# Eight resident image tiles in the spectral passes, and two image steps of the mix asked for before the last tile is done

## The chip, the cores and the metric

The kernel runs on one core of one Trainium2 chip. The metric is device time in microseconds (us) of one execution; a kernel's time is the median over its runs.

## The reference, cut to what matters

A batch of 8 images x, each with 64 channels and 192 x 192 pixels in fp32, goes through one block. With `rfft2` and `irfft2` over the image axes and 32 x 32 kept modes:

```python
h = group_norm(x, gn1)                              # per image and group of 8 channels: mean, variance
h = irfft2(two_layer_mlp(rfft2(h)[:32, :32])) + h   # the AFNO step
h = h + x
residual = h
feats = gelu(conv1x1(group_norm(h, gn2), fe))
shared = sum(gelu(conv1x1(feats, shared_w[s])) / 2 for s in range(2))
gate_w = top-4 softmax weights of a small MLP on feats.mean(pixels)   # 4 of 16 experts for each image
out = shared + sum(gelu(conv1x1(feats, expert_w[e])) * gate_w[e]) + residual
```

The whole of x is read twice: the first group norm needs the mean and the mean square of a whole image, and the modes need every pixel, before the first pixel of h can be written.

## The kernel before, in words

Every engine's order is written out by hand, with semaphores between the engines. The program has two stages.

**Spectral passes.** An image is read in 8 tiles, one for each group of channels (NG = 8). A tile is 128 partitions of four channels by three image rows each, 2304 columns (XT), 1.18 MB, and is loaded by SP with two DMAs (`tiles`, L357). TensorE takes it through the first half of the transform (`f1`, L453), ScalarE copies the product out (L673), TensorE turns it (`turn`, L463), and ScalarE writes it to its place (L681). VectorE squares the same tile and sums the squares (`squares`, L847); of this only the sum counts, and the squared values go to a scratch area that nothing reads. After the eighth tile of an image, TensorE runs the second half of the transform (`modes`, L532), and the short chain on the modes (L544 to L586) is spread between the tiles of the next image. So there are eight passes of tiles: image 0 alone, then seven passes of a hardware loop in which image b's modes and image b+1's tiles run together, and then the modes of image 7 alone, which is where the second stage starts. GpSimd stores the modes of each image in DRAM.

Tiles sit in `big_h`, a buffer of 20480 columns of 4 bytes. The kernel before has four slots (SLOTS = 4) in its columns 0 to 9216, and two areas for the squares behind them, up to column 13824. SP asks for tile t when both f1 and the squares of tile t - 4 are done: it waits on `s_f1` and `s_square` at L350 to L353 (the trace puts both waits at L329). After 24 tiles SP also asks for the modes of image 0, kept in columns 18432 to 20480 until VectorE puts them in order (L881).

**Mix.** `big_h` then holds h as two halves of 10240 columns, a ring of ten steps of 1024 columns in each half. An image has nine steps. Image step n of image 0 is loaded with two DMAs into columns 1024 n to 1024 (n + 1) of both halves (`load_x`, L376). VectorE scales it and adds the inverse transform (`image`, L856), which comes from TensorE: `round_of_g` (L481) builds g in `g_all` from the modes in eight rounds, and `srows` (L493) multiplies it out. Then `fe` (L505) and its Gelu (L691) make the features, and the convolutions of the two shared and four chosen experts (L623), their Gelu (L745) and the sums (L1006) fill the rest of the time.

Around the change SP's queue reads: the last tile; wait until f1 and squares of all 64 tiles are done (L373, L374); step 0; wait until all eight rounds of g are done (the line at n == 1); steps 1 and 2; and from step 3 on one step for each two that VectorE has written. `g_all` is written first by ScalarE in those rounds (L686).

Of the kernel before, what the change touches and what calls it, by code (L numbers as in the profile page):

```python
# [13 lines left out]
B, C, H, W = 8, 64, 192, 192  # L14
# [15 lines left out]
CG = 8  # L30
NG = C // CG
YR = 3
YP = H // YR
XT = CG // 2 * YR * W
SLOTS = 4


QROW = HH // 2
# [6 lines left out]
STEPS = Q2 // STEP  # L45
# [9 lines left out]
OPEN = 16  # L55
# [156 lines left out]
def build(nc, d, out):  # L212
    ctx = ExitStack()
    with ctx:
# [3 lines left out]
        def sem(name):  # L218
            return ctx.enter_context(nc.semaphore(name))
# [4 lines left out]
        big_h = sb("big_h", [P, 2 * RING * STEP])  # L224
        big_f = sb("big_f", [P, HW2])
        g_all = sb("g_all", [P, HH, C])
# [43 lines left out]


        xt = [big_h[:, s * XT:(s + 1) * XT].rearrange("p (j u r x) -> p u j r x", u=2, j=2, r=YR) for s in range(SLOTS)]
        sq = [big_h[:, (SLOTS + n) * XT:(SLOTS + n + 1) * XT].rearrange("p (c n) -> p c n", c=CG // 2) for n in range(2)]
        tt = big_f[0:HH, 0:2 * KR * C].rearrange("p (h k c) -> p h k c", h=2, k=KR)
        o = 2 * KR * C

# [10 lines left out]

        s_xt = [sem(f"xt_loaded{s}") for s in range(SLOTS)]
        s_mst, s_ml, s_m0 = sem("modes_stored"), sem("modes_loaded"), sem("first_modes_in_order")
        s_f1, s_t, s_tr, s_tt = sem("f1_done"), sem("t_written"), sem("t_turned"), sem("turned_written")  # L290
        s_square = sem("squared")
# [40 lines left out]
        def _(sp):  # L332
# [17 lines left out]
            def tiles(r):  # L350
                for s in range(SLOTS):
                    sp.wait_ge(s_f1, OPEN + r * SLOTS + s - SLOTS + 1)
                    alone(sp)  # L353
# [35 lines left out]
            def store_halves(b, n):  # L389

                sp.wait_ge(s_store[n % SSEMS], 16 * OPEN + (b * STEPS + n) // SSEMS * 32)
                for c in range(2):
                    sp.wait_ge(s_add, OPEN + b * BLOCKS + last_block(n) + 1 + c)
                    for p, rows in enumerate(halves):
                        sp.dma_start(out_c[b, p, :, :, n * STEP + c * BANK:n * STEP + (c + 1) * BANK],
                                     h_q[rows, :, pair_cols(b, 2 * n + c)]).then_inc(s_store[n % SSEMS], 16)

            sp.wait_ge(s_f1, OPEN + B * NG)
            sp.wait_ge(s_square, OPEN + B * NG)
            for n in range(STEPS):  # L400
                if n == 1:
                    sp.wait_ge(s_g, ROUNDS)
                if n >= 3:
                    sp.wait_ge(s_h, OPEN + 2 * (n - 3) + 1)
                load_x(0, n)
# [30 lines left out]
        def _(pe):  # L436
# [7 lines left out]
            def f1(b, q):  # L444

                s = q % SLOTS
                pe.wait_ge(s_xt[s], (b * 2 + q // SLOTS + 1) * 32)
                pe.wait_ge(s_t, OPEN + b * NG + q)
                alone(pe)
                for r in range(YR):  # L450
                    for u, to in enumerate(halves):
                        for k, rows in enumerate(halves):
                            i = mm(ps[to, k, 0:2 * W], con["by"][rows, r * KR:(r + 1) * KR], xt[s][rows, u, :, r, :],  # L453
                                   start=(r == 0), stop=(r == YR - 1))
                i.then_inc(s_f1, 1)
# [175 lines left out]
            for m in range(B * BLOCKS):  # L631
                b, i, _, _ = kind(m)
# [181 lines left out]
        def _(dve):  # L814
# [24 lines left out]
            def squares(b, q):  # L839

                s = q % SLOTS
                dve.wait_ge(s_xt[s], (b * 2 + q // SLOTS + 1) * 32)
                dve.wait_ge(s_square, OPEN + b * NG + q - 1)
                for c in range(CG // 2):
                    n = q * (CG // 2) + c
                    xv = big_h[:, s * XT + c * YR * W:s * XT + (c + 1) * YR * W]
                    i = v.tensor_tensor_reduce(out=sq[q % 2][:, c, :], in0=xv, in1=xv, scale=1.0,  # L847
                                               scalar=0.0, op0=MUL, op1=ADD, accum_out=sq_cg[:, n:n + 1])
                i.then_inc(s_square, 1)
# [117 lines left out]
            for w in ("w1", "w2"):  # L967
                q = par[w][C:P, 0:C]
# [75 lines left out]
            for m in range(B * BLOCKS):  # L1044
                b, i, _, _ = kind(m)
# [28 lines left out]
```

## Time and profile before

| | us |
|---|---|
| median of 3 runs | 1640.79 (1637.06 to 1641.95) |
| the profiled execution's own time | 1642.26 |
| its span, first to last instruction | 1640.6 |
| PE busy in the span | 1501.0 (91%) |
| DVE busy | 1456.7 (89%) |
| ACT busy | 1295.0 (79%) |
| mean granted TensorE clock | 0.985 |

PE is TensorE, DVE VectorE, ACT ScalarE, POOL GpSimd, SP the engine whose queue asks for the loads and stores. The times in the views are microseconds from the span's start. Busy shares are sums over stages with different limits, so each stage is read by its own waits. In a row of a timeline the bracket at the end is the idle time of that engine just before, and what ended it; "issue" there means that the profile shows nothing that the engine waited for. The granted clock is in parts of 2.4 GHz: 0.5 is the 1.2 GHz level. A DMA share of 1 means that the sixteen DMA engines had packets in hand all the time.

### The profile page before, as it was taken

The page shows a single profiled execution, that of the slowest core. Times are in us where ns is not written, and L with a number is a line of the kernel's source. Part 1 is how long each engine was busy: PE and PEld are TensorE (multiplying, and loading weights), DVE is VectorE, ACT ScalarE, POOL GpSimd, SP SyncE. Part 2 cuts the span into 40 slices and gives each one's busy share as a digit, 9 for nine tenths or more (in the row PEclk, how much of TensorE's full clock was granted, in tenths as well). Part 3 has the DMA queues.
Part 4 walks back from the last instruction along what each step waited for, and adds up shares of the span by engine and source line. Part 5 has one row for each costly group of instructions (what it writes and reads, how often), then busy time and mean ns, then how long its engine had stood idle before and what let it go on. Part 6 is the DMA issues. An engine that isn't in the chain of part 4 may idle for free.

```text
span 1640.6 us, 43496 instructions
## 1 busy us (share of the span) xinstructions
PE 1501.0 (91%) x18000; PEld 635.5 (39%) x18000; DVE 1456.7 (89%) x1533; ACT 1295.0 (79%) x1487; POOL 81.9 (5%) x91
## 2 busy tenths in 40 slices
PE   4799999999899999999999999999999999999897
PEld 2354555445443343333333433333333334333211
DVE  3577777776699998999999999989999999999998
ACT  2244544444599999899999999998999999999997
POOL 2000000000010001000100100010001001000100
PEclk9899999999999999999999999999999999999999
DMA  9999999994925762676278357636761783576034
GB/s 203 194 219 240 227 223 232 213 220 112 202 27 130 194 155 44 166 175 125 52 186 218 42 129 188 160 47 156 173 136 42 195 206 53 125 183 160 4 104 128
DMA packets 202956, 245.55 MB, mean 150 GB/s; under 512 B 129800, under 2 KB 131152, under 8 KB 202800
## 3 DMA queue, kind: packets, MB, share of 16 engines
q1 hardware_dynamic: 200064, 236.15, 63.0%
q0 software_dynamic: 2736, 7.15, 1.4%
q8 instruction: 119, 1.95, 0.5%
q14 instruction: 37, 0.30, 0.1%
HBM read 161.46 MB, written 81.79 MB: 148 GB/s over the span
## 4 chain that ended last, share of the span: by engine, by line
PE 52%; issue 20%; ACT 20%; DVE 3%; DMA 2%; POOL 1%; SPq 0%; POOLq 0%; DVEq 0%; ACTq 0%; PEldq 0%
PE ps L623 33%; ACT y_buf L745 18%; PE ps L493 8%; PE ps L505 7%; DMA big_h<-x 2%; PE ps L481 1%; DVE big_h L1006 1%; PE ps L453 1%; ACT g_all L686 1%; ACT big_f L691 1%; DVE big_h L847 0%; PE ps L463 0%; PE ps L532 0%; PE ps L559 0%; SPq L357 0%
## 5 line engine op out<-in xcount | busy, mean ns | idle before, releaser
L745 ACT ACTIVATE y_buf<-ps,w_sel 128x1024 f32<-128x1024 f32 x576 | 621.2, 1114 | 67.4 <-PE ps L623 67.4
L1006 DVE SCALAR_TENSOR_TENSOR big_h<-y_buf,gate,big_h 128x2048 f32<-128x2048 f32 x287 | 664.4, 2345 | 4.5 <-ACT y_buf L745 2.4
L623 PE MATMUL ps<-big_f,w_sel 64*64 64x512 f32 x4608 | 597.7, 606 | 50.6 <-ACT y_buf L745 50.6
L1006 DVE SCALAR_TENSOR_TENSOR big_h<-y_buf,big_h 128x2048 f32<-128x2048 f32 x144 | 326.8, 2287 | 8.6 <-ACT y_buf L745 5.7
L745 ACT ACTIVATE y_buf<-ps,w_cols 128x1024 f32<-128x1024 f32 x288 | 312.5, 1113 | 21.2 <-PE ps L623 20.9
L623 PE MATMUL ps<-big_f,w_sh 64*64 64x512 f32 x2304 | 301.7, 602 | 17.0 <-ACT y_buf L745 16.9
L623 PEld LDWEIGHTS ps<-big_f,w_sel 64*64 64x64 f32 x4608 | 136.0, 132 | 410.0 <-ACT y_buf L745 303.2
L847 DVE CUSTOM_DVE_ANT_0 big_h<-big_h 128x576 f32<-128x576 f32 x256 | 177.9, 754 | 40.7 <-DMA big_h<-x 35.8
L856 DVE SCALAR_TENSOR_TENSOR big_h<-big_h,alpha,ps 128x1024 f32<-128x1024 f32 x144 | 183.3, 1273 | 14.5 <-PE ps L493 14.5
L691 ACT ACTIVATE big_f<-ps,febias 128x1024 f32<-128x1024 f32 x144 | 159.5, 1107 | 17.0 <-PE ps L505 17.0
L493 PEld LDWEIGHTS ps<-c_ix,g_all 64*64 64x64 f32 x3840 | 137.5, 134 | 81.9 <-issue 75.9
L453 PE MATMUL ps<-big_h,c_by 64*64 64x384 f32 x1536 | 145.6, 511 | 25.8 <-DMA big_h<-x 25.7
L505 PE MATMUL ps<-big_h,fe_b 64*64 64x512 f32 x1152 | 153.0, 592 | 6.5 <-DVE big_h L856 4.3
L493 PE MATMUL ps<-c_ix,g_all 64*64 64x192 f32 (+2 forms) x3840 | 154.8, 292 | 0.5 <-ACT big_f L691 0.5
L673 ACT ACTIVATE big_f<-ps 128x768 f32<-128x768 f32 x64 | 51.9, 812 | 122.4 <-PE ps L453 122.0
L623 PEld LDWEIGHTS ps<-big_f,w_sh 64*64 64x64 f32 x2304 | 78.7, 132 | 152.1 <-issue 148.8
L453 PEld LDWEIGHTS ps<-big_h,c_by 64*64 64x64 f32 x1536 | 58.0, 137 | 90.9 <-issue 79.3
L681 ACT ACTIVATE big_f<-ps 96x512 f32<-96x512 f32 x128 | 69.0, 588 | 18.9 <-PE ps L463 18.3
L532 PE MATMUL ps<-big_f,c_bx 96*64 96x512 f32 x256 | 70.2, 710 | 14.2 <-ACT big_f L681 9.4
L505 PEld LDWEIGHTS ps<-big_h,fe_b 64*64 64x64 f32 x1152 | 46.0, 133 | 81.8 <-issue 74.9
L463 PE MATMUL ps<-c_eye,big_f 128*96 128x128 f32 x512 | 68.8, 277 | 4.6 <-ACT big_f L681 4.6
L808 POOL TENSOR_TENSOR gt<-twos,gt 128x1 f32<-128x1 f32 x8 | 20.2, 2522 | 1042.5 <-DVE gt L1016 1042.5
(142 smaller groups left out, 696.9 us busy)
## 6 DMA issues: line engine op xcount, KB each, us to landing
big_h<-x SPq DMA_DIRECT2D x128, 576.0 KB, 9.9
big_h<-x SPq DMA_DIRECT2D x144, 512.0 KB, 7.6
out<-big_h SPq DMA_DIRECT2D x142, 512.0 KB, 6.0
modes_scratch<-big_f POOLq DMA_DIRECT2D x16, 256.0 KB, 6.8
big_h<-modes_scratch SPq DMA_DIRECT2D x64, 64.0 KB, 3.4
big_h<-modes_scratch SPq DMA_DIRECT2D x112, 32.0 KB, 3.4
modes_scratch<-big_f POOLq DMA_DIRECT2D x16, 128.0 KB, 7.0
w_sel<-p_experts SPq DMA_DIRECT2D x32, 32.5 KB, 1.8
```

What stands on the lines that cost most here:

```text
L453: i = mm(ps[to, k, 0:2 * W], con["by"][rows, r * KR:(r + 1) * KR], xt[s][rows, u, :, r, :], start=(r == 0), stop=(r == YR - 1))
L463: i = nc.tensor.transpose(ps[0:HH, 2 + xc, c * P:(c + 1) * P], t_sb[q % 2][:, c, xc * HH:(xc + 1) * HH], con["eye"][:, :])
L493: i = mm(ps[to, bank + q, at:at + width], g_all[k, p * QROW + y, :], con["ix"][k, x:x + width], start=True, stop=True)
L505: i = mm(ps[to, bank + p, :], fe_b[k, :], h_q[k, q, pair_cols(b, v)], start=True, stop=True)
L532: i = mm(ps[kh * KR:(kh + 1) * KR, 4 + bank, :], con["bx"][:, (xc * 2 + ri) * KR:(xc * 2 + ri + 1) * KR], tt_k[:, xc, ri, k:k + 8, :], sta ...
L623: i = mm(ps[to, 2 * c + q, :], w[rows, :], big_f[rows, v * PAIR + p * BANK:v * PAIR + (p + 1) * BANK], start=True, stop=True)
L681: i = a(dst, src, ACT.Copy)
L691: a(big_f[:, v * PAIR:(v + 1) * PAIR].rearrange("p (a n) -> p a n", a=2), ps[:, bank:bank + 2, :], ACT.Gelu, bias=febias[:, b:b + 1], accu ...
L745: a(y_buf[m % YBUFS][:, :, c, :], ps[:, 2 * c:2 * c + 2, :], ACT.Gelu, bias=bias).then_inc(s_gelu, 1)
L847: i = v.tensor_tensor_reduce(out=sq[q % 2][:, c, :], in0=xv, in1=xv, scale=1.0, scalar=0.0, op0=MUL, op1=ADD, accum_out=sq_cg[:, n:n + 1])
L856: stt(hv, hv, alpha[:, b:b + 1], ps[:, bank:bank + 2, :], MUL, ADD).then_inc(s_h, 1)
L1006: stt(hv, y_buf[m % YBUFS].rearrange("p q j n -> p q (j n)"), 0.5 if i < SBLOCKS else gate[:, k:k + 1], hv, MUL, ADD)\
```

## The change

The change sets SLOTS to NG, eight, so that each of an image's eight tiles has its own slot, in columns 0 to 18432 of `big_h`. The two areas for the squares move to the start of `g_all`. Tile t is now asked for when tile t - 8 is done, and the two waits on a loaded tile count once per image. At the end SP waits until all but the last two tiles are done by f1 and squares, asks for steps 0 and 1 of image 0 (their columns lie in the slots of tiles 0, 4 and 5), waits for the last two tiles, and then, after the eight rounds of g, asks for step 2.

```diff
--- before.py
+++ after.py
@@ -32,7 +32,7 @@
 YR = 3
 YP = H // YR
 XT = CG // 2 * YR * W
-SLOTS = 4
+SLOTS = NG
 
 
 QROW = HH // 2
@@ -270,7 +270,7 @@
 
 
         xt = [big_h[:, s * XT:(s + 1) * XT].rearrange("p (j u r x) -> p u j r x", u=2, j=2, r=YR) for s in range(SLOTS)]
-        sq = [big_h[:, (SLOTS + n) * XT:(SLOTS + n + 1) * XT].rearrange("p (c n) -> p c n", c=CG // 2) for n in range(2)]
+        sq = [g_all[:, :, :].rearrange("p a c -> p (a c)")[:, n * XT:(n + 1) * XT].rearrange("p (c n) -> p c n", c=CG // 2) for n in range(2)]
         tt = big_f[0:HH, 0:2 * KR * C].rearrange("p (h k c) -> p h k c", h=2, k=KR)
         o = 2 * KR * C
 
@@ -395,10 +395,14 @@
                         sp.dma_start(out_c[b, p, :, :, n * STEP + c * BANK:n * STEP + (c + 1) * BANK],
                                      h_q[rows, :, pair_cols(b, 2 * n + c)]).then_inc(s_store[n % SSEMS], 16)
 
+            for done in (s_f1, s_square):
+                sp.wait_ge(done, OPEN + B * NG - 2)
+            for n in range(2):
+                load_x(0, n)
             sp.wait_ge(s_f1, OPEN + B * NG)
             sp.wait_ge(s_square, OPEN + B * NG)
-            for n in range(STEPS):
-                if n == 1:
+            for n in range(2, STEPS):
+                if n == 2:
                     sp.wait_ge(s_g, ROUNDS)
                 if n >= 3:
                     sp.wait_ge(s_h, OPEN + 2 * (n - 3) + 1)
@@ -444,7 +448,7 @@
             def f1(b, q):
 
                 s = q % SLOTS
-                pe.wait_ge(s_xt[s], (b * 2 + q // SLOTS + 1) * 32)
+                pe.wait_ge(s_xt[s], (b + 1) * 32)
                 pe.wait_ge(s_t, OPEN + b * NG + q)
                 alone(pe)
                 for r in range(YR):
@@ -839,7 +843,7 @@
             def squares(b, q):
 
                 s = q % SLOTS
-                dve.wait_ge(s_xt[s], (b * 2 + q // SLOTS + 1) * 32)
+                dve.wait_ge(s_xt[s], (b + 1) * 32)
                 dve.wait_ge(s_square, OPEN + b * NG + q - 1)
                 for c in range(CG // 2):
                     n = q * (CG // 2) + c
```

On SP at the end of the tile loop the queue before reads as follows (`squared` and `f1_done` are the waits for tiles, `g_done` that for the rounds of g, `h_written` counts VectorE's image steps):

```order
L369 REGISTER_ALU
L369 COMPARE_AND_BRANCH
L376 DMA big_h<-x 64x2x1024 [waits x_loaded0,squared,f1_done]
L376 DMA big_h<-x 64x2x1024
L376 DMA big_h<-x 64x2x1024 [waits x_loaded1,g_done]
L376 DMA big_h<-x 64x2x1024
L376 DMA big_h<-x 64x2x1024 [waits x_loaded2]
L376 DMA big_h<-x 64x2x1024
L376 DMA big_h<-x 64x2x1024 [waits x_loaded0,h_written]
L376 DMA big_h<-x 64x2x1024
```

and in the changed kernel:

```order
L369 REGISTER_ALU
L369 COMPARE_AND_BRANCH
L376 DMA big_h<-x 64x2x1024 [waits x_loaded0,squared,f1_done]
L376 DMA big_h<-x 64x2x1024
L376 DMA big_h<-x 64x2x1024 [waits x_loaded1]
L376 DMA big_h<-x 64x2x1024
L376 DMA big_h<-x 64x2x1024 [waits g_done,x_loaded2,squared,f1_done]
L376 DMA big_h<-x 64x2x1024
L376 DMA big_h<-x 64x2x1024 [waits x_loaded0,h_written]
L376 DMA big_h<-x 64x2x1024
```

The first four DMAs, steps 0 and 1, now stand ahead of the wait for g, and a second wait on tiles stands with it ahead of step 2. The threshold of the first wait is lower by two, which these rows don't tell.

On TensorE, inside the hardware loop at the tile with q = 4 (`xt_loaded` is the arrival of a slot's tile), before:

```order
L564 MATMUL ps<-big_f,w_w 128x512 [waits o1_written]
L564 MATMUL ps<-big_f,w_w 128x512
L447 ISA
L448 REGISTER_ALU [waits xt_loaded0]
L453 MATMUL ps<-big_h,c_by 64x384 [waits t_written]
L453 MATMUL ps<-big_h,c_by 64x384 x11
L463 MATMUL ps<-c_eye,big_f 96x128 [waits turned_written,t_written]
```

and in the changed kernel, whose lines are four higher:

```order
L568 MATMUL ps<-big_f,w_w 128x512 [waits o1_written]
L568 MATMUL ps<-big_f,w_w 128x512
L452 REGISTER_ALU [waits xt_loaded4]
L457 MATMUL ps<-big_h,c_by 64x384 [waits t_written]
L457 MATMUL ps<-big_h,c_by 64x384 x11
L467 MATMUL ps<-c_eye,big_f 96x128 [waits turned_written,t_written]
```

The matmuls and their order are the same; the tile comes from slot 4 and not from slot 0, and one instruction that worked out the wait's value is gone.

## Rows read from the trace of the kernel before

**Rows 1.** the page, busy tenths of PE and of DMA in 40 slices of 41 us

```profile
PE   4799999999899999999999999999999999999897
...
DMA  9999999994925762676278357636761783576034
```

**Rows 2.** the matmuls of L453 from 72 us to 387 us and what they waited for

```profile
L453 PE MATMUL ps<-big_h,c_by x1344: 482/482/534, 73.1 to 382.3; 64*64 64x384 f32 x192
...
  DMA big_h<-x: 0.5, 1
```

**Rows 3.** what the squares of L847 waited for, 72 to 395 us: us, times

```profile
  DMA big_h<-x: 2.1, 1
```

**Rows 4.** waits of SP's queue from 72 to 391 us: us, times, longest

```profile
SPq L329 <- PE ps L453: 129.9, 38, 17.3
...
SPq L374 <- DVE sq_cg L847: 22.6, 1, 22.6
```

**Rows 5.** busy us per engine (count), PEclk, DMA share, GB/s in four stretches

```profile
5.00:72.00 67.00, 40.75 (x284) 19.37 (x286) 33.13 (x110) 16.78 (x26) 8.15 (x17) 0.87 1.03 222
...
117.00:164.00 47.00, 43.70 (x496) 23.29 (x496) 35.60 (x105) 21.85 (x30) 3.24 (x6) 0.93 1.06 238
...
209.00:257.00 48.00, 44.70 (x504) 23.54 (x504) 37.39 (x110) 22.02 (x31) 3.23 (x6) 0.93 1.01 228
257.00:304.00 47.00, 43.70 (x496) 23.12 (x488) 34.96 (x102) 21.68 (x30) 3.23 (x6) 0.93 0.96 217
```

**Rows 6.** timeline of PE, 190 to 210 us: start, us, line, idle before it

```profile
195.59 2.17 PE L453 MATMUL ps<-big_h,c_by 64*64 64x384 f32 x24 [0.52 <-DMA big_h<-x]
...
202.43 7.09 PE L532 MATMUL ps<-big_f,c_bx 96*64 96x512 f32 x32 [1.35 <-ACT big_f L681]
```

**Rows 7.** timeline of PE, 145 to 165 us

```profile
154.52 10.12 PE L532 MATMUL ps<-big_f,c_bx 96*64 96x512 f32 x32 [1.35 <-ACT big_f L681]
```

**Rows 8.** timeline of DVE, 161 to 172 us

```profile
163.56 0.76 DVE L847 CUSTOM_DVE_ANT_0 big_h<-big_h 128x576 f32<-128x576 f32 x1 [2.13 <-DMA big_h<-x]
...
168.80 1.23 DVE L888 COPY big_f<-ps 128x1024 f32<-128x1024 f32 x1 [2.44 <-PE ps L544]
```

**Rows 9.** what the matmuls of L453 waited for up to 72 us: us, times

```profile
  DMA big_h<-x: 25.2, 8
```

**Rows 10.** busy us, clock, DMA share and GB/s around the end of the tiles

```profile
378.00:390.00 12.00, 9.86 (x86) 5.56 (x80) 10.29 (x38) 5.35 (x10) 2.67 (x5) 1.00 0.25 66
...
399.00:404.00 5.00, 4.61 (x167) 3.91 (x160) 2.88 (x13) 3.96 (x6) 0.56 (x1) 1.00 0.01 3
404.00:424.00 20.00, 15.80 (x266) 9.48 (x265) 11.75 (x17) 7.33 (x10) 0.00 (x0) 0.91 0.95 211
```

**Rows 11.** SP's timeline, two stretches

```profile
390.75 1.21 SPq L376 DMA_DIRECT2D big_h<-x  x2
...
403.87 3.32 SPq L376 DMA_DIRECT2D big_h<-x  x4
```

**Rows 12.** timeline of DVE, 379 to 386 us

```profile
382.34 0.08 DVE L847 DVE_READ_ACCUMULATOR2_ANT sq_cg<- 128x1 f32 x1
```

**Rows 13.** L856, the image steps, whole run: what they waited for

```profile
L856 DVE SCALAR_TENSOR_TENSOR big_h<-big_h,alpha,ps x144: 1264/1273/1284, 406.9 to 1520.8; 128x1024 f32<-128x1024 f32 x144
...
  PE ps L493: 14.5, 10
```

**Rows 14.** timeline of PE, 402 to 426 us

```profile
405.71 1.10 PE L493 MATMUL ps<-c_ix,g_all 64*64 64x192 f32 x24
...
416.51 1.07 PE L505 MATMUL ps<-big_h,fe_b 64*64 64x512 f32 x2 [1.50 <-DVE big_h L856]
419.76 0.85 PE L505 MATMUL ps<-big_h,fe_b 64*64 64x512 f32 x3 [2.19 <-issue]
...
420.54 2.63 PE L493 MATMUL ps<-c_ix,g_all 64*64 64x192 f32 x21
```

**Rows 15.** DMA by queue from 396 to 440 us: packets, MB, share

```profile
q8 instruction: 6, 0.10, 1.1%
```

## The prediction

> **What bounds the kernel.** The change touches the spectral passes and the first 50 us of the mix, so I first read where these lie. In the page's slices of 41 us [rows 1] the DMA engines are at nine tenths or more for ten slices, some 400 us, and fall off where the mix begins. TensorE is at nine tenths in the same slices. The shares alone don't say which of the two sets the pace, and that is the question on which all hangs: more slots can only help where an engine waits for a tile.
>
> The view of the waits answers it. From 72 to 387 us, seven passes with 1344 matmuls of f1, TensorE waited for a tile once, 0.5 us [rows 2]. VectorE's squares waited for one once, 2.1 us [rows 3]. SP, the other way round, waited 129.9 us in 38 waits for f1 to free a slot [rows 4]. So the loads are the ones that wait, and TensorE sets the pace of a pass: the reader is to see that a DMA share near 1 and an engine that hardly waits for DMA can stand together. The stretches by pass say how close the race is. A pass moves eight tiles, 9.44 MB, and 0.79 MB of modes stored, 10.2 MB; at 217 to 238 GB/s [rows 5] that is 43 to 47 us, and the stretches of a pass from 117 and from 209 us, cut where f1 of a new image starts, are 47 and 48 us long [rows 5].
>
> The first pass is the exception. Up to 72 us f1 waited for its tiles 25.2 us in all, eight times [rows 9], and there the loads bound the kernel. But they do it by rate: the DMA share from 5 to 72 us is 1.03 at 222 GB/s [rows 5], so the engines were never without work although only four tiles could be asked for.
>
> At the seam to the mix, SP's first step is asked for at 390.75 us, and the four DMAs of steps 1 and 2 from 403.87 us on [rows 11]. From 399 to 404 us the DMA share is 0.01 [rows 10]. There is room for what the change does. Whether it is worth anything is told by who waits for an image step: the 144 instructions of L856 sat idle ten times, 14.5 us in all, each time for TensorE's L493 and never for a load [rows 13].
>
> **The change part by part.**
>
> *Eight slots, first pass.* Nothing is asked for faster than the DMA engines already carry it: eight tiles of 1.18 MB at 222 GB/s are 42.5 us, and that stays. The term is 0. Its bounds: if a small hole between tiles closes, a gain of some 1 us; if the constants from GpSimd's queue are held up behind more tiles in flight, a loss of about as much, and those are used only after the last tile of this pass.
>
> *Eight slots, the seven other passes.* The one wait of f1 goes, 0.52 us at 195.59 us [rows 6]. It is on the path, since TensorE goes on without a gap but for its waits on ScalarE. The squares' wait of 2.13 us at 163.56 us goes too, but the next instruction of VectorE, the copy of L888, waited 2.44 us for TensorE anyway [rows 8]; what is won there is given back at once, 0. SP's other waits of these passes only get shorter or move; nothing stands behind them but loads that are now earlier still. The load of image 0's modes, twelve DMAs after tile 23, moves past nothing that is late: VectorE puts them in order only after the last square. So the term is -0.5 us. Doing away with a register instruction in each pass and halving the number of SP's loop passes is 0: TensorE's queue hides the first, SP's waits the second.
>
> *The squares' scratch in `g_all`.* The same 256 instructions of the same shape write to another place in the same memory. `g_all` is first written by ScalarE in the rounds of g, and these wait for VectorE's last square. The term is 0.
>
> *Steps 0 and 1 ahead.* SP can now ask for them when tile 61 is squared, at 382.4 us, where its last sum is read [rows 12]. That is 8 us ahead for step 0 and 21 us ahead for step 1. Step 2 moves ahead by the pair of DMAs that stood before it, 1.2 us by the 1.21 us of the pair at 390.75 us [rows 11]. From 378 to 390 us the DMA share is 0.25 [rows 10], so they collide with little. The cover is the whole chain of the last image's modes on TensorE and VectorE: no image step waited for its load [rows 13], so all of it comes to 0. Steps 3 and later are tied to `s_h`, which VectorE counts, and stay where they are. The added wait on the last two tiles is met where step 0's was before, 390.75 us, long before the rounds of g are done.
>
> One thing in this stretch I can't exclude. At 419.76 us TensorE resumes after 2.19 us in which it waited for nothing that the profile shows, in the middle of the eight matmuls of an fe [rows 14]. Right after, it ran at a lower clock: 21 matmuls of L493 took 2.63 us where 24 had taken 1.10 us at 405.71 us, 1.7 us more than the same number at that rate, and the granted clock from 404 to 424 us is 0.91 [rows 10, 14]. The DMA share was 0.95 then [rows 10], and the instruction queue fetched six blocks from 396 to 440 us [rows 15]. If that gap is a fetch held up behind the image steps, the change thins the traffic by one step at that moment and could take away 2.2 + 1.7 = 3.9 us; if instead the fetches at the end of the passes now meet steps 0 and 1, it could add one such gap, +3.9 us. Between -3.9 and +3.9 I take 0, since the sum of the traffic is the same and only its hour moves. The Trainium skill says, under "Runtime: NRT & Kernel Launch", section "Instruction fetch mechanics", that crossing a block boundary costs little and is mostly hidden; by that rule both bounds would be 0, and this case's gap of 2.19 us stands against it as far as it is a fetch, which the trace doesn't show.
>
> *The sum.* -0.5 us against the profiled execution's own 1642.3 us gives 1641.8 us. That execution was 1.5 us above the median of the runs, so against the median 1640.8 us the forecast is 1640.3 us. What a measurement of this kernel can tell from no change is about 0.3%, 4.9 us; the forecast is ten times smaller than that.
>
> **The rivals.**
>
> *The passes were bound by loads after all.* The DMA share of 0.95 to 1.06 in the passes [rows 5] speaks for it: deeper asking would let them run at the best rate seen, 238 GB/s, 10.2 MB in 43 us and not 47, four us in each of seven passes, 28 us, which gives 1613 us. The 0.5 us of f1's waits [rows 2] speaks against it, as do SP's 129.9 us [rows 4]. Chance 0.03.
>
> *The clock falls more often (slower).* The 32 matmuls that open a pass take 7.09 us when the clock is full [rows 6] and 10.12 us when it fell to 1.2 GHz [rows 7]. Both come after the same 1.35 us wait for ScalarE and a few short ones before it. Of the eight such groups in the timeline five were slowed like this, by 1.7 to 3.3 us, and three were not. That some are slowed and others not under the same waits says that it hangs on where the pass falls in time, and the change moves every pass a little. It decides from two more slowed groups on: 2 x 3.03 - 0.5 = +5.6 us, 1646.4 us, chance 0.10. Two or three fewer is as likely a draw the other way: 1634 to 1631 us, chance 0.09. The runs' spread of 5 us for one kernel fits such draws.
>
> *The gap on TensorE at 419.76 us goes*: 1640.3 - 3.9 = 1636.4 us, chance 0.12. *One more such gap comes*: 1644.2 us, chance 0.06. Both lie within 0.3%.
>
> *The change doesn't do what it says*, because SP reaches the new slots no earlier: against it stands that every wait of SP at a tile is for f1 or squares of four tiles back [rows 4], and these counts fall by four. Its time is that of no change, 1640.8 us, and it is part of the forecast's case.
>
> **How the numbers follow.** The forecast, 1640.3 us, has chance 0.60; the rivals 0.03, 0.10, 0.09, 0.12 and 0.06. Faster by over 0.3% is the first rival and the good draws of the clock, 0.12. Slower by over 0.3% is the bad draws, 0.10. The rest, 0.78, is within. The range takes in the two cases of the gap and part of the draws of the clock: 1635.5 to 1645.0 us.
>
> **What would show it.** In the changed kernel's profile f1 of the seven later passes should wait for no load at all, and SP's waits for f1 should remain long, now eight tiles back. The DMA share of the second pass should rise, as it no longer waits for slots. Steps 0 and 1 should be asked for near 382 us after the start, step 2 near 404 us, and the mix should begin at the same time within 1 us. The first pass's 25.2 us of waits should stay. The prediction is wrong if the stretch between two L532 groups gets shorter without a change of the clock in it, if a wait of VectorE's image steps for a load appears, or if the eight L532 groups add up to over 6 us more or less than before.

## The result and the profile after

Over ten runs each, the changed kernel takes 1628.32 us (1627.40 to 1636.84) and the kernel before 1638.92 us (1631.46 to 1644.55). The ratio is 0.9949, with a 95% interval of 0.9930 to 0.9968. A second set of runs of the same changed kernel, told below, gave 0.9953 (0.9933 to 0.9973). The forecast was 1640.3 us and "no difference"; the measured gain is 8 to 11 us, beyond 0.3% and below the range.

The profiled execution of the changed kernel has a span of 1626.3 us against 1640.6 us, 14.3 us less. I cut both at three points that the timelines show: f1 of the second image, the eighth L532 group, and the first convolution. (The pass group of 32 matmuls, L532, is L536 in the changed kernel, f1's L453 is L457, fe's L505 is L509, and so on, four lines higher; the lines of each experiment's kernel are moved by a few in the same way.)

| stretch | before | after |
|---|---|---|
| start to f1 of image 1's first tile | 73.1 | 72.7 |
| from there to the eighth L532 group | 314.3 | 303.8 |
| the eighth group to the first convolution | 48.5 | 44.9 |
| the rest | 1204.7 | 1204.9 |

So 10.5 us came out of the passes and 3.6 us out of the seam (the stretch from the last group to the first convolution); the mix did not change. The 10.5 us can be added up from the timelines: the four slowed groups of before were 3.0, 3.0, 3.3 and 1.7 us over 7.09 us, 11.1 us in all, f1's wait for a tile was 0.5 us, and a new gap of 1.05 us goes off. On the page of the changed kernel (busy tenths in 40 slices) the DMA row and TensorE's look as before [rows 1]:

```profile
PE   4789999998999999999999999999999999999886
...
DMA  9999999974825671874477257627752782575034
```

In the passes, f1 of the changed kernel waited for no tile from 72 to 387 us; the next view answers to [rows 2], and what is gone is its one line with 0.5 us. SP's wait for f1 fell from 129.9 us to 2.9 us [rows 4]; its time now lay in the DMA instructions themselves, 2086 ns each in the median (last section). The "issue" row counts all short pauses between f1's matmuls that end on nothing the profile shows:

```profile
L457 PE MATMUL ps<-big_h,c_by x1344: 482/482/534, 72.7 to 371.5; 64*64 64x384 f32 x192
...
  issue: 47.9, 194
...
SPq L374 <- DVE sq_cg L851: 32.3, 1, 32.3
SPq L329 <- DVE sq_cg L851: 30.5, 12, 5.2
SPq L329 <- PE ps L457: 2.9, 3, 1.5
```

The reader is to see in TensorE's timeline that the group that opens a pass is at full clock after the same 1.35 us wait that stood before the slow one [rows 7], and that earlier, in image 1's pass, f1 had a gap that the kernel before did not have. All seven groups after the first took 7.09 us in this execution; in the profile of before, four of these seven were slowed.

```profile
104.21 2.17 PE L457 MATMUL ps<-big_h,c_by 64*64 64x384 f32 x24 [1.05 <-issue]
...
155.30 7.09 PE L536 MATMUL ps<-big_f,c_bx 96*64 96x512 f32 x32 [1.35 <-ACT big_f L685]
```

In the seam, SP asked for steps 0 and 1 from 371.6 us on, when tile 61 was squared. The image steps waited for L497 alone, 11.3 us where it had been 14.5 us [rows 13]. The gap of 2.19 us at 419.76 us [rows 14] is gone, and so is the lower clock behind it: this is the same place, fe and the L497 group behind it (the two run interleaved), and the stretch's clock and DMA share. From 414 to 418 us, around the start of the old gap, the DMA share had been 1.03; from 404 to 406 us, at the same place of the changed kernel, it is 0.00.

```profile
  PE ps L497: 11.3, 9
...
405.30 1.73 PE L509 MATMUL ps<-big_h,fe_b 64*64 64x512 f32 x6 [1.50 <-DVE big_h L860]
...
406.86 0.59 PE L509 MATMUL ps<-big_h,fe_b 64*64 64x512 f32 x2
406.94 1.39 PE L497 MATMUL ps<-c_ix,g_all 64*64 64x192 f32 x20
...
402.00:424.00 22.00, 16.83 (x280) 10.17 (x280) 14.87 (x26) 11.33 (x17) 2.67 (x5) 1.00 0.79 185
```

### The profile page after: what moved, and what is told of

The parts are those of the page before. It is cut to its first block, busy times and chain, and to the rows that moved or that the text cites. A ratio compares the mean times of both kernels' runs of the same rounds, so it can differ in the third digit from the quotient of the medians.

```text
span 1626.3 us, 43474 instructions
## 1 busy us (share of the span) xinstructions
PE 1487.1 (91%) x18000; PEld 632.0 (39%) x18000; DVE 1456.5 (90%) x1533; ACT 1294.9 (80%) x1487; POOL 81.9 (5%) x91
## 4 chain that ended last, share of the span: by engine, by line
PE 51%; ACT 22%; issue 20%; DVE 3%; DMA 2%; SPq 1%; POOL 1%; POOLq 0%; DVEq 0%; ACTq 0%; PEldq 0%
PE ps L627 32%; ACT y_buf L749 19%; PE ps L497 8%; PE ps L509 7%; DMA big_h<-x 1%; SPq L357 1%; PE ps L485 1%; ACT g_all L690 1%; DVE big_h L1010 1%; PE ps L457 1%; ACT big_f L695 1%; DVE g_all L851 0%; PE ps L467 0%; PE ps L536 0%; PE ps L563 0%
## 5 line engine op out<-in xcount | busy, mean ns | idle before, releaser
L851 DVE CUSTOM_DVE_ANT_0 g_all<-big_h 128x576 f32<-128x576 f32 x256 | 177.8, 754 | 37.6 <-DMA big_h<-x 33.5
L860 DVE SCALAR_TENSOR_TENSOR big_h<-big_h,alpha,ps 128x1024 f32<-128x1024 f32 x144 | 183.6, 1275 | 11.3 <-PE ps L497 11.3
L457 PE MATMUL ps<-big_h,c_by 64*64 64x384 f32 x1536 | 144.3, 507 | 28.2 <-DMA big_h<-x 27.1
L497 PEld LDWEIGHTS ps<-c_ix,g_all 64*64 64x64 f32 x3840 | 136.5, 133 | 81.6 <-issue 75.7
L509 PE MATMUL ps<-big_h,fe_b 64*64 64x512 f32 x1152 | 152.3, 590 | 4.1 <-DVE big_h L860 4.1
L497 PE MATMUL ps<-c_ix,g_all 64*64 64x192 f32 (+2 forms) x3840 | 153.2, 291 | 0.5 <-ACT big_f L695 0.5
L457 PEld LDWEIGHTS ps<-big_h,c_by 64*64 64x64 f32 x1536 | 57.5, 136 | 92.5 <-issue 80.5
L509 PEld LDWEIGHTS ps<-big_h,fe_b 64*64 64x64 f32 x1152 | 46.0, 133 | 79.6 <-issue 72.9
L536 PE MATMUL ps<-big_f,c_bx 96*64 96x512 f32 x256 | 58.8, 612 | 12.6 <-ACT big_f L685 9.4
## 6 DMA issues: line engine op xcount, KB each, us to landing
big_h<-x SPq DMA_DIRECT2D x128, 576.0 KB, 21.5
```

Of the source, the lines that this page charges most:

```text
L497: i = mm(ps[to, bank + q, at:at + width], g_all[k, p * QROW + y, :], con["ix"][k, x:x + width], start=True, stop=True)
L509: i = mm(ps[to, bank + p, :], fe_b[k, :], h_q[k, q, pair_cols(b, v)], start=True, stop=True)
L536: i = mm(ps[kh * KR:(kh + 1) * KR, 4 + bank, :], con["bx"][:, (xc * 2 + ri) * KR:(xc * 2 + ri + 1) * KR], tt_k[:, xc, ri, k:k + 8, :], sta ...
L860: stt(hv, hv, alpha[:, b:b + 1], ps[:, bank:bank + 2, :], MUL, ADD).then_inc(s_h, 1)
```

## The experiments

The theories, as they stood when the runs were made. **C**: with four slots the clock falls more often in the passes. **D, S**: the passes' difference is a lucky draw, and only the seam is systematic. **P**: the clock falls by the moment at which a pass ends, and eight slots only move that moment, by the gap of 1.05 us in image 1's pass. **L, M**: four slots make tiles late, above all behind the twelve loads of image 0's modes, and eight slots cover them.

| kernel | median us | ratio to before (95%) | profiled run, us | slowed groups 2 to 8 | step 1 | seam |
|---|---|---|---|---|---|---|
| before, again | 1640.7 | 1.0017 (1.0005 to 1.0030) | 1640.3 | 3 | 37.1 | 49.4 |
| scratch alone | 1639.4 | 1.0014 (0.9996 to 1.0031) | 1641.5 | 4 | 37.1 | 48.4 |
| eight slots alone | 1633.0 | 0.9976 (0.9962 to 0.9991) | 1640.8 | 2 | 38.3 | 50.0 |
| seam alone | 1634.5 | 0.9976 (0.9963 to 0.9989) | 1636.3 | 3 | 37.2 | 46.0 |
| before, delay of 2 | 1638.9 | 1.0004 (0.9987 to 1.0020) | 1635.5 | 0 | 38.2 | 48.5 |
| before, delay of 6 | 1640.8 | 1.0028 (1.0013 to 1.0043) | 1637.2 | 0 | 41.9 | 48.9 |
| before, filled | 1639.4 | 1.0007 (0.9996 to 1.0017) | 1641.8 | 0 | 37.1 | 53.8 |
| changed, filled | 1633.9 | 0.9972 (0.9959 to 0.9985) | 1637.0 | 0 | 38.5 | 50.1 |
| late modes | 1638.9 | 1.0004 (0.9984 to 1.0024) | 1633.9 | 1 | 37.1 | 49.9 |
| late modes, seam | 1634.6 | 0.9966 (0.9947 to 0.9985) | 1635.8 | 3 | 37.1 | 44.9 |
| changed, delay of 4 | 1640.6 | 1.0010 (0.9989 to 1.0031) | 1640.0 | 2 | 43.2 | 46.4 |
| changed, filled in the loop | 1630.0 | 0.9955 (0.9936 to 0.9974) | 1629.9 | 0 | 38.4 | 45.5 |
| late modes, seam, delay | 1628.9 | 0.9946 (0.9921 to 0.9970) | 1636.9 | 2 | 39.9 | 46.4 |
| four ahead first | 1635.4 | 0.9976 (0.9961 to 0.9991) | 1632.8 | 2 | 37.1 | 44.9 |
| changed, again | 1629.1 | 0.9953 (0.9933 to 0.9973) | 1628.9 | 0 | 38.3 | 44.8 |

"Step 1" is the time from the end of the first L532 group to the start of the second, "seam" that from the eighth group to the first convolution, less 3 us where the eighth group itself was slowed; both, and the slowed groups, are of the one profiled execution, which is not always near the median. The two kernels of before and after in the first table have steps of 37.1 and 38.3 us. The first row is a warning: the same kernel against itself gave 1.0017, with an interval that leaves out 1, so a difference of 0.2% between two kernels needs more than its interval to stand on.

**The kernel before again, and the change in parts.** The first has no edit. `slots_alone` leaves SP's end as it was; `seam_alone` keeps four slots (the wait of `squares` is changed as that of f1); `scratch_alone` moves the squares' scratch and nothing else:

```diff
--- the changed kernel
+++ slots_alone
-            for done in (s_f1, s_square):
-                sp.wait_ge(done, OPEN + B * NG - 2)
-            for n in range(2):
-                load_x(0, n)
...
-            for n in range(2, STEPS):
-                if n == 2:
+            for n in range(STEPS):
+                if n == 1:
--- the changed kernel
+++ seam_alone
-SLOTS = NG
+SLOTS = 4
...
-                pe.wait_ge(s_xt[s], (b + 1) * 32)
+                pe.wait_ge(s_xt[s], (b * 2 + q // SLOTS + 1) * 32)
--- the kernel before
+++ scratch_alone
-        sq = [big_h[:, (SLOTS + n) * XT:(SLOTS + n + 1) * XT].rearrange("p (c n) -> p c n", c=CG // 2) for n in range(2)]
+        sq = [g_all[:, :, :].rearrange("p a c -> p (a c)")[:, n * XT:(n + 1) * XT].rearrange("p (c n) -> p c n", c=CG // 2) for n in range(2)]
```

> The kernel before, unchanged, as a second draw of the same thing. Theory C (the passes' TensorE clock): the slowed groups of L532 come often with four slots, so its runs should show a mean granted clock of 0.984 to 0.989 and lie near 1638 us, and its profile should have three to six slowed groups of eight. Theory D (a draw): the many slowed groups of the first profile were luck, runs lie anywhere from 1631 to 1645 us with clocks as wide as those of the changed kernel, 0.987 to 0.994. Both: ratio to before 1.000.

> Eight slots and the scratch in g_all, with the seam's loads as before. Theory C: the passes lose their slowed groups, clock 0.991 to 0.994, some 6 to 7 us faster than before, near 1632 us; the 2.19 us gap of TensorE in the seam stays, with a lower clock behind it. Theory S (the seam is all that is systematic, the rest is luck): within 1 us of before, near 1638 us.

> Four slots and the scratch in g_all, with image steps 0 and 1 asked for ahead. Both theories: the gap of 2.19 us in the seam and the lower clock behind it go, 3.5 to 4 us. Theory C: the passes keep their slowed groups, so the time is near 1635 us and the profile shows three or more of them. Theory S: near 1629 to 1635 us, with as few slowed groups as the changed kernel.

> Only the squares' scratch in g_all, four slots, loads as before. Both theories: no change, 1638 us, ratio 1.000 within 0.002. If it is faster by over 3 us, the place of the scratch matters and neither theory holds.

No gain of the scratch shows. Slots and seam are worth about 0.24% each, 4 us, and together 0.5%: the parts add up. That is little against the 0.17% between equal kernels, but the single runs bear it out: 9 of the 12 runs of `slots_alone` and 4 of the 11 of `seam_alone` took 1630.1 to 1633.5 us, and the fastest of the 35 runs of before beside them 1634.05 us. Theories D and S fall with `slots_alone`, whose median granted clock was 0.991 against 0.988, and whose seam still has the gap, here in TensorE's timeline:

```profile
415.93 1.12 PE L505 MATMUL ps<-big_h,fe_b 64*64 64x512 f32 x3 [2.04 <-issue]
...
105.47 1.84 PE L453 MATMUL ps<-big_h,c_by 64*64 64x384 f32 x20 [1.05 <-issue]
```

The second row is the gap of 1.05 us of the changed kernel again, in image 1's pass. The gap in the seam of 2.0 to 2.5 us, in the middle of an fe, is in every profile with the old seam that leaves TensorE's instructions as they were (before, before again, scratch alone, slots alone, late modes, and the two delays on the kernel before), and in none with the new seam and the same instructions. So asking for steps 0 and 1 ahead removes it. The lower clock behind it did not go in every profile: in that of `seam_alone` the clock was 0.50 from 414 to 416 us, and its seam is 1.1 us longer than the changed kernel's. `seam_alone` shows the slowed groups of four slots in the row that answers to [rows 7]:

```profile
110.56 10.11 PE L536 MATMUL ps<-big_f,c_bx 96*64 96x512 f32 x32 [1.35 <-ACT big_f L685]
```

**Idle time added (theory P against L).** Two, or six, more GpSimd operations of 0.54 us in image 1's pass alone, ahead of the one that VectorE waits for there (the cut leaves out the declaration of the small buffer `spare`):

```diff
                 pool.wait_ge(s_var, 2 * b + 1)
+                if first:
+                    for k in range(2):
+                        nc.gpsimd.tensor_tensor(spare[:, k:k + 1], st[:, 5:6], mhalf[:, 0:1], ALU.pow)
```

> The kernel before (four slots, old seam) with two more GpSimd powers of some 0.56 us each, in the pass of image 1 alone, ahead of the one that VectorE waits for: TensorE's pass is some 1.1 us later once, and nothing else changes. Theory P (eight slots win only by moving the passes to a moment at which the clock doesn't fall, through the 1.05 us gap that TensorE has in that pass with eight slots): added work makes it faster, slowed groups of L532 after the first go from three or four to none to two, time near 1633 us, like slots_alone. Theory L (four slots make TensorE or the DMA wait in a way that lets the clock fall): it stays at 1638 to 1640 us, or 1 us more.

> The same with six powers, some 3.4 us later once. Theory P: if only the moment counts, a larger delay need not be better: the profiles put the slowed groups at 44 us steps with stretches of low clock of 6.8 or 3.4 us, so a shift of 3.4 us should bring the passes back to the bad moment, three or four slowed groups, 1638.6 + 3.4 = 1642 us. Theory L: 1638.6 + 3.4 = 1642 us as well; the pair with delay_2ops decides, P wants 1633 and 1642, L wants 1639.7 and 1642.

They took 1638.9 us (ratio 1.0004, 0.9987 to 1.0020) and 1640.8 us (1.0028, 1.0013 to 1.0043). Neither theory had both numbers. In both profiles no group after the first was slowed, as P wanted of the first and not of the second. But both profiles are of short executions, the third shortest and the shortest of twelve: of the runs of `delay_2ops` six took 1635.4 to 1637.3 us, as its profiled one did, and six took 1640.5 to 1645.2 us, of which there is no profile. What kept even the shorter half from P's 1633 us is in VectorE's and TensorE's timelines:

```profile
164.59 0.76 DVE L851 CUSTOM_DVE_ANT_0 big_h<-big_h 128x576 f32<-128x576 f32 x1 [2.42 <-DMA big_h<-x]
...
170.03 0.76 DVE L851 CUSTOM_DVE_ANT_0 big_h<-big_h 128x576 f32<-128x576 f32 x1 [1.12 <-DMA big_h<-x]
...
176.13 3.05 PE L560 MATMUL ps<-big_f,w_w 128*128 128x512 f32 x4 [2.85 <-DVE big_f L911]
```

The passes ahead ran at full clock, so the passes came to tiles 25 and 26 before these had landed; the squares waited 3.5 us, and TensorE waited 2.85 us for VectorE behind them and then ran at the lower clock for 3.4 us. That pass is 4 us longer. In the profile of before the same squares waited 2.1 us and it was hidden [rows 8], because a slowed group had just given the loads 3 us. So with four slots a part of a gain in the clock is taken back by late tiles, which is what M says.

**The gap filled (is it idle time that lowers the clock).** Three matmuls of 192 columns into the bank that the group overwrites, in the 1.35 us wait:

```diff
-                pe.wait_ge(s_tt, OPEN + (b + 1) * NG)
                 pe.wait_ge(s_stw, OPEN + 2 * b)
                 alone(pe)
+                for _ in range(3):
+                    mm(ps[:, 4, 0:W], con["eye"][:, :], con["iy"][:, :], start=True, stop=True)
+                pe.wait_ge(s_tt, OPEN + (b + 1) * NG)
+                alone(pe)
```

> The kernel before, with three matmuls of 192 columns (some 1.1 us, into a bank that the next group overwrites) in TensorE's wait of 1.35 us ahead of each group of L532. Theory P: the low clock comes from the idle time at the end of a pass, so with the gap filled no group but perhaps the first is slowed, wherever the passes fall; 10 us faster than before, near 1629 us, and runs close together. If the clock falls for another reason (heat, power), the slowed groups stay and the time is 1638 us or more.

> The changed kernel with the same three matmuls in each gap. Theory P: the median stays near 1628 us, since most of its runs have no slowed group, the runs at 1634 and 1637 us disappear, and with the first group at full clock it may reach 1625 us. If the fill costs, because the group starts later, 0.3 us a pass, 2 us slower.

1639.4 us (1.0007, 0.9996 to 1.0017) and 1633.9 us (0.9972, 0.9959 to 0.9985). In both profiles all seven groups after the first took 7.09 us, as P had it; the first was still slowed (9.0 and 10.4 us). The times are not P's. In `before_filled` tiles were late again (TensorE waited 2.77 us for VectorE at 177.09 us and 1.54 us for a tile at 197.16 us). And both have a gap in the seam at another place, in the group of L493 and not in the fe, and longer than the ones there: the filling adds 24 instructions ahead of it. TensorE's rows of `before_filled`, then of `after_filled`:

```profile
246.62 1.14 PE L526 MATMUL ps<-c_iy,c_eye 128*128 128x192 f32 x6
248.04 7.09 PE L535 MATMUL ps<-big_f,c_bx 96*64 96x512 f32 x32 [0.28 <-ACT big_f L684]
...
407.47 0.72 PE L493 MATMUL ps<-c_ix,g_all 64*64 64x128 f32 x14
413.10 1.54 PE L493 MATMUL ps<-c_ix,g_all 64*64 64x192 f32 x10 [4.92 <-issue]
...
406.21 0.72 PE L497 MATMUL ps<-c_ix,g_all 64*64 64x128 f32 x14
409.65 0.81 PE L497 MATMUL ps<-c_ix,g_all 64*64 64x192 f32 x10 [2.72 <-issue]
```

Both kernels stop behind the same 14th matmul, for 4.9 us with the old seam and for 2.7 us with the new one. A gap that moves with the number of instructions could be a late instruction fetch; the trace does not name it, and this stays argued. Loads beside it can't be the whole of it either: from 408 to 412 us the DMA share was 1.03 in `before_filled`, but from 406.9 to 409.6 us, over the gap of 2.7 us of `after_filled`, it was 0.04. The Trainium skill, "Runtime: NRT & Kernel Launch", section "Instruction fetch mechanics", says that crossing a block is mostly hidden; if the gaps of 1.05 to 4.9 us here are fetches, they were not hidden, and no run here shows that they are.

**One of the two kept at a time (M against P).** `late_modes` moves the twelve loads of image 0's modes behind the last tile, `late_modes_seam` does the same to `seam_alone`, `after_delay` puts four of the GpSimd operations into the changed kernel, and `after_fill_loop` fills its gap with one matmul of 512 columns, in the loop alone:

```diff
-            sp.wait_ge(s_mst, MSTORES)
-            ...
             with sp.Fori(3 * NG // SLOTS, B * NG // SLOTS) as r:
                 tiles(r)
+            sp.wait_ge(s_mst, MSTORES)
+            ...
```

and in `after_fill_loop`:

```diff
+                if tiles:
+                    pe.wait_ge(s_stw, OPEN + 2 * b)
+                    alone(pe)
+                    mm(ps[:, 4, :], con["eye"][:, :], wgt_s[:, 0:BANK], start=True, stop=True)
                 pe.wait_ge(s_tt, OPEN + (b + 1) * NG)
```

> The kernel before (four slots, old seam), with the twelve loads of image 0's modes behind the last tile and not behind tile 23. Theory M (what eight slots give is cover for the tiles behind these twelve loads, 25 to 27, whose lateness made VectorE and TensorE wait whenever the passes ahead of them ran at full clock): the squares of image 3's pass wait for no tile, the stretch between L532 groups there never has the 2.8 us wait, median 3 to 6 us better than before, 1633 to 1635 us. Theory P (only the moment of the passes counts, and that is set by the 1.05 us gap that eight slots bring): no such gap here, so three or more slowed groups remain and the time is 1638 us.

> Four slots, the scratch in g_all, image steps 0 and 1 ahead, and the twelve loads behind the last tile: everything of the change but the four more slots. Theory M: as fast as the changed kernel, 1628 to 1630 us. Theory P: 1634 us, like seam_alone.

> The changed kernel with four more GpSimd powers in the pass of image 1 alone, some 2.2 us later once. Theory P: this moves the passes back to the moment at which the clock falls, three or more slowed groups, some 8 us on top of the delay: 1636 to 1639 us. Theory M: no tile is late with eight slots, so only the delay is paid: 1630.5 us.

> The changed kernel with one matmul of 512 columns (0.99 us) in TensorE's wait ahead of each group of L532, in the hardware loop alone, so that the code behind the loop moves by four instructions and not by 24 as in after_filled. If after_filled's 5 us loss came from the gap in the seam growing (2.7 us with the instructions moved) and not from the fill, this one has no slowed group after the first, a seam as short as the changed kernel's (45 us), and a median at or 1 us under 1628 us, without runs at 1634 to 1637 us. If the fill itself costs, 1631 us or more.

No tile was late in `late_modes`, and it gained nothing in the median, so M alone falls (its profile, of its second shortest run, has one slowed group, where P wanted three or more). The median of `late_modes_seam` is that of `seam_alone`; its ratio, 0.9966, lies between that and the changed kernel's, three of its twelve runs took 1626.6 to 1628.6 us, and its interval doesn't part it from either. `after_delay` took 1640.6 us (1.0010, 0.9989 to 1.0031), by the ratios 10 us more than the changed kernel for 2.2 us of delay: its profile has two slowed groups, the second and the eighth, and a stretch of lower clock in the delay's own gap. That is P's side, though with one slowed group fewer and 1.6 us more than it wanted. `after_fill_loop` took 1629.95 us (0.9955, 0.9936 to 0.9974), no group slowed but the first, and is not faster than the changed kernel. Its profile is 1.9 us longer: 1.6 us of that lie ahead of the end of the first group, and 0.6 us in the seam, where TensorE waited 2.15 us for VectorE, and had waited 1.50 us, and ran the fe behind it at a lower clock (last row; 0.50 from 408 to 410 us):

```profile
155.55 1.02 PE L530 MATMUL ps<-y_buf,c_eye 128*128 128x512 f32 x2
156.98 7.09 PE L540 MATMUL ps<-big_f,c_bx 96*64 96x512 f32 x32 [0.40 <-ACT big_f L689]
...
407.13 1.66 PE L509 MATMUL ps<-big_h,fe_b 64*64 64x512 f32 x8 [2.15 <-DVE big_h L864]
```

**Eight slots without the gap, and the gap without eight slots.** In `four_ahead_first` SP asks for the first 24 tiles only four ahead; `late_modes_seam_delay` is `late_modes_seam` with two of the GpSimd operations:

```diff
-            def tiles(r):
+            def tiles(r, ahead=SLOTS):
                 for s in range(SLOTS):
-                    sp.wait_ge(s_f1, OPEN + r * SLOTS + s - SLOTS + 1)
+                    sp.wait_ge(s_f1, OPEN + r * SLOTS + s - ahead + 1)
...
             with sp.Fori(0, 3 * NG // SLOTS) as r:
-                tiles(r)
+                tiles(r, 4)
```

> The changed kernel, eight slots and all, but for its first 24 tiles SP waits as with four slots (tile t when tile t - 4 is done), and from tile 24 on as with eight. Theory P: the gap of 1.05 us in image 1's pass does not come, the step from the end of the first L532 group to the next is 37.1 us and not 38.3 us, slowed groups come in most runs, median 1633 to 1636 us. Theory M (cover from tile 24 on is what counts): 1628 us.

> late_modes_seam (four slots, nothing late, new seam; 1634.6 us) with two more GpSimd powers, 1.1 us of idle time once, in image 1's pass. Theory P: the step is 38.2 us as with eight slots, the slowed groups go, 1628 to 1630 us, faster with more waiting in it. Theory M: 1634.6 + 1.1 = 1635.7 us.

> The changed kernel unchanged, for a second profile and more runs. Theory P: the gap in image 1's pass and the step of 38.3 us are there again, one or no slowed group after the first, median 1627.5 to 1630 us. If its profile shows three slowed groups or its median is over 1633 us, the first result was a lucky draw.

All three medians came out as P had them: 1635.4 us with eight slots and no gap, 1628.9 us with four slots, no late tile and 1.1 us of added waiting, 1629.1 us for the changed kernel. The profile of `late_modes_seam_delay` did not: its step is 39.9 us and not 38.2 us, as TensorE ran at the lower clock behind the added wait, and two groups are slowed. In TensorE's timeline of `four_ahead_first` f1 has no gap and the group behind it is slowed; in the changed kernel's second profile it is the other way round:

```profile
104.18 2.17 PE L457 MATMUL ps<-big_h,c_by 64*64 64x384 f32 x24
...
111.02 10.40 PE L536 MATMUL ps<-big_f,c_bx 96*64 96x512 f32 x32 [1.35 <-ACT big_f L685]
...
105.20 2.17 PE L457 MATMUL ps<-big_h,c_by 64*64 64x384 f32 x24 [1.06 <-issue]
...
112.04 7.09 PE L536 MATMUL ps<-big_f,c_bx 96*64 96x512 f32 x32 [1.35 <-ACT big_f L685]
```

The gap, 1.05 to 1.20 us long, is in all six profiles of kernels that ask eight tiles ahead from the start, and in none of the other eleven profiles. The DMA share and GB/s around it differ, here from 96 to 106 us of the changed kernel and then of `four_ahead_first`:

```profile
96.00:106.00 10.00, 8.94 (x138) 5.30 (x129) 9.13 (x23) 5.81 (x8) 0.41 (x1) 1.00 1.05 223
...
96.00:106.00 10.00, 9.99 (x206) 6.24 (x198) 9.72 (x24) 6.56 (x10) 0.00 (x0) 1.00 0.92 195
```

The difference comes after 104 us: from 100 to 104 us the share was 1.04 in both, from 104 to 106 us 1.06 against 0.42. That goes with the gap and doesn't show its cause.

**How far this carries.** That asking eight ahead in the first 24 tiles matters is well supported: no run of `four_ahead_first` was under 1632.0 us, while 15 of the 22 runs of the changed kernel took at most 1630.3 us. That it matters by the length of the step is in part argued. For it speaks that, with the new seam, 4 of 35 runs of the three kernels with the short step took at most 1630.5 us, and 19 of 29 runs of the changed kernel and `late_modes_seam_delay`. Against it stand three things. The pair that changes the step alone, `late_modes_seam` and its delay, has intervals that overlap (0.9947 to 0.9985, 0.9921 to 0.9970) and only 7 runs on one side. The added waits of 1.1 us gave a step of 38.2 us in one profile and of 39.9 us in another. And one kernel's runs fall into two groups: 5 of 12 of the changed kernel's second set took 1635.8 to 1637.9 us, at a clock of 0.987 to 0.989 against 0.992 to 0.994. What decides between the two in one execution stays open.

## Why the prediction was wrong, point by point

- **What bounds the passes** held. TensorE set the pace, no load did, and the rival of load-bound passes (28 us) did not come. The direct term of the eight slots, 0.5 us of f1's waits, had the right size, but it left out the gap of 1.05 us that came with them.
- **The step that failed in the passes** is the rival "The clock falls more often (slower)", as a draw that is as likely to be better as worse, with the term of eight slots kept at -0.5 us. The slowed groups are no even draw between the two kernels: of the kernels without a filled gap, the seven profiles with a step of 37.1 or 37.2 us have 20 slowed groups of 49 after the first, the four of 38.2 or 38.3 us have 2 of 28 (the three of 39.9 to 43.2 us, with added waits, have 4 of 21). Eight slots were worth 4 us by the ratio of `slots_alone`, 5.6 us by its median against the 1638.6 us of before beside it, and the clock's rise from 0.988 to 0.991 is of that size. Asking eight ahead in the first 24 tiles is what brings it; that it does so by the 1.05 us in which TensorE stands still, and by the hour of the passes behind it, is the reading that fits best, and is not fully shown.
- **The rivals were priced one at a time.** The good draw of the clock (1634 to 1631 us) and the gap that goes (1636.4 us) came together, in the passes and in the seam, and gave 1628.3 us; no case of the prediction had both.
- **"SP's other waits only get shorter" and late tiles.** Taken as 0, from the profile of before alone. `delay_2ops` shows that this 0 held there because a slowed group had given the loads time; with the passes ahead at full clock the four slots cost 4 us in image 3's pass. The eight slots gave fewer slowed groups and the cover for them. Cover alone was not enough: `late_modes` had no late tile and gained nothing.
- **The steps 0 and 1 ahead** were taken as 0, between -3.9 and +3.9 us. The lower bound was what happened: `seam_alone` gained 0.24%, 4 us, and the changed kernel's seam was 3.6 us shorter in its profile, by the gap of 2.2 us and the lower clock behind it, which I had put at 2.2 + 1.7 us. The argument for 0, that the traffic only changes its hour, was the fault: with the loads asked for earlier the gap at this place was gone in every profile with the same instructions. Whether it was a fetch stays open.
- **The scratch** at 0, the first pass at 0 and the image steps that never wait for a load held.
- **What the changed profile should show**: no wait of f1 for a load, steps 0 and 1 at tile 61 (371.6 us, as the passes were over sooner), a higher DMA share in the second pass (1.05 against 0.83 from 72 to 96 us), the first pass unchanged (27.1 us of waits against 25.2 us), all held. "SP's waits for f1 should remain long" did not (2.9 us), and "the mix should begin at the same time within 1 us" did not (14 us earlier). The last sign of being wrong came too: the eight L532 groups add up to 11 us less than before.

## What to carry to other kernels

A program of equal passes with a short wait at a fixed place can meet the lower clock in one pass after another, 3 us at a time, and in this case a change that did not touch TensorE's work changed how often. So before a change is held to be worth nothing, cut both profiles at the start of each pass and compare the distances: lumps of up to 3 us at some passes, with a lower granted clock in them, are clock and not work. One profile is one draw: see where its time lies among the kernel's runs before reading it as the kernel's. And a wait that the profile shows as hidden is hidden by what is slow beside it; ask what shows when that gets faster.

## What the hardware showed that I had not expected

- **A DMA instruction can itself be held up.** With eight slots an issue on SP took 2086 ns in the median and up to 7832 ns, against 599 and 1154 ns with four slots, and a tile's half took 21.5 us to land against 9.5 us. The first two rows are of the changed kernel from 72 to 340 us, the issue in ns and the landing in us (min/median/max), the last two of before.

```profile
L357 SPq DMA_DIRECT2D big_h<-x x97: 598/2086/7832, 71.7 to 337.9; - x97
...
DMA to landing us min/median/max: 12.6/21.5/24.2
...
L357 SPq DMA_DIRECT2D big_h<-x x92: 598/599/1154, 75.6 to 337.6; - x92
...
DMA to landing us min/median/max: 4.9/9.5/15.4
```

- **With the gap filled, no later group was slowed.** One matmul of 1.02 us in each 1.35 us wait, or three shorter ones, and the clock fell at none of the 20 filled groups after the first in three profiles; without it, at 3 or 4 of 7 in the three profiles of before, before again and `scratch_alone`. That is not proof that the filling did it, since four kernels without it (the changed one twice, and the two delays on before) had none of 28 slowed either. No filled kernel was faster than the changed one.
- **Less idle time can go with more time.** `four_ahead_first` does away with the gap of 1.05 us and took 1635.4 us against 1629.1 us. The other way round, 1.1 us of waiting added to `late_modes_seam` took the median from 1634.6 to 1628.9 us, but with overlapping intervals.
